# First norms of the second stage spread over three slots, and the last accumulating store held back until the last transposes have landed

### What does this kernel compute?

```python
xn = layernorm(x)                                   # no gain or bias
# attention branch, a gated linear scan over the sequence
y = rmsnorm(xn) * gamma
q, kv, a = split(y @ w_qkva.T)                      # 3 x 1024
out_attn = q * scan(lambda s, t: sigmoid(a_t) * s + kv_t)
# feed-forward branch, 1024 -> 4096 -> 1024, ternary weights, int8-like inputs
h = layernorm(xn, ln1_g, ln1_b)
h = bitlinear(h, w1, b1)                            # rows scaled by 127/absmax and rounded,
h = gelu(h)                                         # weights scaled by 1/mean|w|, rounded to -1, 0, 1
h = layernorm(h, ln2_g, ln2_b)
h = bitlinear(h, w2, b2)
return x + out_attn + h
```

### Which lines change?

The first norm is split into two functions: `ln1_affine`, which needs the loaded gain and bias, and `ln1_absmax`. Tile 0's whole norm moves from the end of slot 58 into slot 57, ahead of that slot's weight roundings, together with the wait for the loads of gain and bias. Tile 1's affine part goes to the end of slot 58, its absolute maximum to the end of slot 59. ScalarE scales tile 0 in slot 58 (before: 59); tile 1 stays in slot 60. At the end, GpSimd's accumulating store of tile 30 also waits until the four transposes of tile 31 have landed.

```diff
--- before.py
+++ after.py
@@ -182,7 +182,7 @@
             else:
                 e.wait_ge(s_xl[n % 4], 16 * (n // 4))
 
-        def ln1_scales(v, n):
+        def ln1_affine(v, n):
 
             r = n % 2
             x_ready(v, n)
@@ -195,6 +195,10 @@
             v.drain()
             v.scalar_tensor_tensor(U1[:, r, :], U1[:, r, :], ST_E[:, n:n + 1], BL1[:, :], A.mult, A.add)
             v.drain()
+
+        def ln1_absmax(v, n):
+
+            r = n % 2
             v.reduce_max(TL[:, 0:1], U1[:, r, :], axis=AX, apply_absolute_value=True)
             v.drain()
             v.tensor_scalar(TL[:, 1:2], TL[:, 0:1], 1e-5, 1.0 / 127.0, A.max, A.mult)
@@ -202,6 +206,11 @@
             v.reciprocal(ST_S1[:, n:n + 1], TL[:, 1:2])
             v.tensor_scalar(ST_D1[:, n:n + 1], TL[:, 1:2], SW[:, 1:2], None, A.mult)
             v.drain().then_inc(s_vd, 1)
+
+        def ln1_scales(v, n):
+
+            ln1_affine(v, n)
+            ln1_absmax(v, n)
 
         def ln1_quant(v, n):
 
@@ -464,6 +473,9 @@
                     v.tensor_tensor(AF[:, s % 2, :], PS[3 * (s % 2) + 2][:, :], KS[:, s % 2, :],
                                     A.mult).then_inc(s_mul, 1)
                     v.tensor_copy(STATE[:, j:j + 1], KS[:, s % 2, 511:512])
+                    if s == 57:
+                        v.wait_ge(s_g1l, 16 * 6)
+                        ln1_scales(v, 0)
                     for k in range(96, 128):
                         if job_slot(k) == s:
                             round_item(k)
@@ -499,10 +511,10 @@
                             mean_scale(w)
                     if s == 60 or s == 61:
                         ln1_quant(v, s - 60)
-                    if s == 58 or s == 59:
-                        if s == 58:
-                            v.wait_ge(s_g1l, 16 * 6)
-                        ln1_scales(v, s - 58)
+                    if s == 58:
+                        ln1_affine(v, 1)
+                    if s == 59:
+                        ln1_absmax(v, 1)
 
             def a_scalar(sc):
                 sc.wait_ge(s_const, 1)
@@ -583,8 +595,8 @@
                                 sum_item(k)
                         elif job_slot(k) + (1 if k >= 96 else 0) == s:
                             sign_item(k)
-                    if s == 59 or s == 60:
-                        act_r1(sc, s - 59)
+                    if s == 58 or s == 60:
+                        act_r1(sc, (s - 58) // 2)
                 sc.activation(SCR[:, :], CST[:, 0:1], ACT.Gelu)
                 atb(NSLOT - 1)
 
@@ -671,6 +683,9 @@
 
                 def accumulate(n):
                     g.wait_ge(s_of, n + 1)
+                    if n == NTL - 2:
+                        for c in range(4):
+                            g.wait_ge(s_qt[c], 16 * NTL)
                     g.wait_ge(s_xo[n % 4], 16 * (n // 4 + 1))
                     g.dma_start(rows(out_h, n), OUTF[:, n % 2, :], accum_op=A.add).then_inc(s_acc[n % 2], 16)
 
```

### What did one profiled run look like?

One profiled execution on the slowest core, in us unless ns is written; L12 is line 12 of the kernel. 1 busy time (PEld: TensorE's weight loads), 2 busy tenths in 40 slices (PEclk: granted clock), 3 DMA queues, 4 the chain that ended last, 5 costly groups with the idle time before them and its releaser, 6 DMA issues.

```text
span 1326.5 us, 20024 instructions; the slowest of 8 cores (1320.2 to 1326.5 us)
## 1 busy us (share of the span) xinstructions
PE 1272.3 (96%) x6113; PEld 570.2 (43%) x6148; DVE 1053.1 (79%) x1699; ACT 750.5 (57%) x1108; POOL 135.1 (10%) x230
## 2 busy tenths in 40 slices
PE   3999999998999999999999899999999999999997
PEld 2444444444434344444444344444444444444443
DVE  6876787768686887887888988888888888888773
ACT  3778677865766555545555455445555445555441
POOL 3030122101211000000100100000000000000000
PEclk9999999999999999999999999999999999999999
DMA  9999499936797567655566565564655575633445
GB/s 270 331 303 303 120 287 320 290 112 169 220 211 200 109 118 122 132 97 97 106 116 114 112 133 111 108 124 99 122 127 97 105 122 104 85 68 66 71 81 88
DMA packets 253403, 197.99 MB, mean 149 GB/s; under 512 B 211824, under 2 KB 220016, under 8 KB 253040
## 3 DMA queue, kind: packets, MB, share of 16 engines
q0 software_dynamic: 32096, 117.46, 34.5%
q1 hardware_dynamic: 221056, 78.97, 30.6%
q10 hardware_dynamic: 144, 0.26, 0.1%
HBM read 105.96 MB, written 41.42 MB: 111 GB/s over the span
## 4 chain that ended last, share of the span: by engine, by line
PE 77%; DVE 11%; DVEq 4%; issue 3%; DMA 3%; ACT 2%; SPq 1%; POOL 0%; ACTq 0%; POOLq 0%
PE pp L915 29%; PE p L945 29%; PE pa L638 15%; PE pp L911 1%; DVE u L770 1%; DMA qx2f<-qx 1%; DVE ks L460 1%; DVEq L462 1%; PE pt L600 1%; DVE bns L363 1%; DVE u L746 1%; DMA wst<-w 1%; DVEq L365 1%; DMA xb<-x 1%; DVE ta L774 1%
## 5 line engine op out<-in xcount | busy, mean ns | idle before, releaser
L915 PE MATMUL pp<-w1t,xf 128*128 128x512 fp8e4 x2048 | 454.7, 380 | 0.0
L945 PE MATMUL p<-w2f,qx2f 128*128 128x512 fp8e4 x1920 | 421.1, 380 | 4.4 <-DVE outf L800 3.6
L638 PE MATMUL pa<-xrf,wqt 128*128 128x512 bf16 x1501 | 341.4, 385 | 7.6 <-DVE ks L460 3.1
L845 ACT ACTIVATE h<-pp,st_d 128x1024 bf16<-128x1024 f32 x128 | 142.5, 1113 | 286.9 <-PE pp L915 286.2
L915 PEld LDWEIGHTS pp<-w1t,xf 128*128 128x128 bf16 x2048 | 195.5, 98 | 242.3 <-issue 16.7
L945 PEld LDWEIGHTS p<-w2f,qx2f 128*128 128x128 bf16 x1920 | 188.2, 98 | 232.6 <-issue 7.6
L638 PEld LDWEIGHTS pa<-xrf,wqt 128*128 128x128 bf16 x1536 | 150.8, 99 | 186.6 <-issue 17.0
L862 ACT ACTIVATE qx2o<-u,cst,st_s 128x1024 f16<-128x1024 f32 x128 | 148.1, 1227 | 115.4 <-DVEq L780 115.4
L746 DVE SCALAR_TENSOR_TENSOR u<-h,ta,g 128x1024 f32<-128x1024 bf16 (+1 forms) x95 | 151.6, 1650 | 6.8 <-ACT qx2o L862 6.4
L854 ACT ACTIVATE sqj<-h 128x1024 bf16<-128x1024 bf16 x128 | 135.3, 1057 | 19.2 <-ACT h L845 0.9
L770 DVE SCALAR_TENSOR_TENSOR u<-u,ta,bl 128x4096 f32<-128x4096 f32 x32 | 143.5, 4484 | 2.8 <-issue 0.4
(11 more groups left out here) (122 smaller groups left out, 881.0 us busy)
## 6 DMA issues: line engine op xcount, KB each, us to landing
wst<-w POOLq DMA_DIRECT2D x44, 512.0 KB, 7.5
xb<-x SPq DMA_DIRECT2D x36, 512.0 KB, 8.8
w2f<-w POOLq DMA_DIRECT2D x32, 512.0 KB, 12.8
out<-xb POOLq DMA_DIRECT2D x31, 512.0 KB, 7.5
out<-outf POOLq DMA_DIRECT2D x31, 512.0 KB, 7.2
xb<-x POOLq DMA_DIRECT2D x28, 512.0 KB, 5.0
at_scr<-atb SPq DMA_DIRECT2D x16, 512.0 KB, 8.5
u<-w POOLq DMA_DIRECT2D x14, 512.0 KB, 7.9
```

Source lines behind the costliest of these rows:

```text
L638: mm = t.matmul(PS[3 * (s % 2) + q][:, :], WQT[:, 3 * j + q, c, :], XRF[:, i % 2, c, :], start=(c == 0), stop=(c == 7))
L845: sc.activation(H1[:, r, 1024 * c:1024 * (c + 1)], PP[g % 3][:, :], ACT.Gelu, scale=ST_D1[:, n:n + 1], accum_out=GT[:, r, 0, c:c + 1]).the ...
L915: mm = t.matmul(o[h], XF1[:, r, k, :], W1T[:, k, 1024 * c + 512 * h:1024 * c + 512 * (h + 1)], start=False, stop=(k == 7))
L945: mm = t.matmul(P[:, 512 * h:512 * (h + 1)], QX2F[:, r, k, :], W2T[:, k, 512 * h:512 * (h + 1)], start=(k == 0), stop=(k == 31))
```

### What were the times without the change?

| what | value |
|---|---|
| time, median of 3 runs | 1327.03 us (1326.71 to 1327.75) |
| the profiled execution, slowest core's span | 1326.5 us (the cores: 1320.2 to 1326.5) |
| TensorE matmul busy | 1272.3 us, 96% of the span |
| VectorE, ScalarE, GpSimd busy | 1053.1, 750.5, 135.1 us |
| a 512 KB weight load into the buffers, issue to landing, median | 7.5 us |
| an accumulating store of 512 KB, issue to landing, median | 7.2 us |

### What was expected?

The prediction took TensorE, 96% busy, to bound the kernel, with VectorE setting the pace at the seam. Seam +0.3 us and end -1.0 us summed to about -0.7 us: 1326.3 us, range 1323.6 to 1328.8.

### What happened to the run time?

Slower: a run takes 1.0% more time than it did.

The changed kernel takes 1342.46 us (median of 5 runs, 1337.78 to 1344.49), the kernel before 1326.77 us on the same chip: a ratio of 1.0103, 95% interval 1.0085 to 1.0121 (the quotient of the two medians, 1.0118, lies inside it). It is 1% slower. The runs also spread more on this chip, 6.7 us against 1.0 us, and from run to run another core is the slowest.

The account below looks back on a forecast made before the run.

Parts of the forecast that it names:

- most likely no change: Whole kernel: time within 0.2% of before, chance 0.58, against faster 0.24 and slower 0.18.
- VectorE would idle some 6.3 us for the bias: Slot 57: VectorE, free at 357.5 us, waits for the bias, landing at about 363.9; before, 3.0 us and smaller load waits.
- VectorE would be about where it was by slot 60: Slot 60: VectorE perhaps 0.8 us later; TensorE's 2.9 us wait cut into two or three of about the same sum.
- the waits for weight loads would go: Before slot 60: VectorE's smaller waits for weight loads vanish, as the loads land while it waits for the bias.
- The seam, put at +0.3 us: From stage A to stage B: net cost +0.3 us, between -1.5 and +2.5 us.
- The way to the other side: Slot 57 roundings some 11 us late delay weight loads, last roundings and first Gelu by 3 us: 1329.5 us; slower, 0.18.
- a wait that goes at the seam is worth about its length: Seam or end: TensorE runs tile after tile behind the seam, so removing a wait gains about its length, no more.
- the wait at the end would give 1 us on the slowest core: Last transposes: holding back the accumulating store removes at most about 2 us on the worst core, -1.0 us for the slowest.

### Why was the prediction wrong?

The prediction was 1326.3 us, within 1323.6 to 1328.8 us, most likely no change; measured were 1342.46 us, 1.03% more than before (0.85 to 1.21%).

The main cause: the change puts two weight roundings of slot 57 behind an early wait for the loaded bias and a 4.7 us norm. GpSimd may issue the next weight loads only when the signs of those chunks are done, so these loads go out about 10 us later (371.33 us in place of 361.64 us on core 1). The DMA engines move nothing for some 7 us, and then four 512 KB weight loads and the 1 MB gain of the second norm are issued within 6 us. The two loads behind the gain land in 12.1 and 14.7 us, and slot 60, the fourth from the end of stage A, waits 3.8 and 2.9 us for them. TensorE starves for 6.0 us and comes back at a granted clock of 0.50. Three runs show it from three sides. With the roundings put ahead of the wait and the norm, all else as changed, the kernel took 1.0007 times the time before (0.9997 to 1.0017). With the 1 MB load alone moved behind the weight loads it took 1.0014 times (0.9994 to 1.0033). And the kernel before, with nothing changed but the weight loads and the gain held back (GpSimd waited 14.4 us before them, in place of 3.0 us), took 1.0088 times (1.0059 to 1.0117); there VectorE also waited 3.7 and 1.1 us for two loads ahead of the gain, which were late by their issue alone.

Point by point:

- That VectorE would idle some 6.3 us for the bias, in place of 3.0 us and some smaller waits for weight loads: the wait for the bias was sized rightly, 6.72 us on core 1 and 5.1 to 6.8 us over all cores.
- That VectorE would be about where it was by slot 60, perhaps 0.8 us later, with TensorE's one wait cut into two or three of the same sum: this held up to there: the scan of slot 60 starts at 381.88 us on core 1, at 381.15 us before, and TensorE had waited 2.98 and 0.96 us, against 2.88 us.
- That the waits for weight loads would go, since the loads land meanwhile: this is the step that failed. It is true of the loads that had been issued, and it forgot those not issued yet: while VectorE waits, nothing releases new ones. The waits move from slot 58 to slot 60 and grow from 2.6 and 1.1 us to 3.8 and 2.9 us on core 1, with little slack behind them. The seam, put at +0.3 us, cost 9.9 us on this core by the first matmul of stage B, and 2.5 to 11.0 us over the eight cores.
- The way to the other side, that roundings put off by 11 us release their loads so late that the last roundings and the first Gelu come 3 us later, at 1329.5 us: that was the right mechanism at a fifth of its size (the median rose by 15.7 us), and held for a side case. How the 3 us were worked out is not said; the only landing time that the prediction gives is 7.5 us, and the two loads behind the 1 MB gain took 12.1 and 14.7 us on core 1 (10.4 and 10.3 us before the change, when they were issued early enough). It also left out what follows: TensorE's slow matmuls (16 in 6.49 us, in place of 3.61) and tile 0's transposes, which come behind the late roundings, so that stage B waits 1.78 us for them on core 1 and up to 3.7 us on others.
- That a wait that goes at the seam is worth about its length: no wait went, but the waits that came cost more than theirs. On core 1 TensorE's waits grew by 8.8 us, and by the first matmul of the second tile it was 11.6 us late; the rest we put down to matmuls at the lower clock.
- That the wait at the end would give 1 us on the slowest core: this was right in sign and about in size. The kernel before, with only that wait added, took 0.9989 times the time before (0.9979 to 0.9999). The changed kernel without that wait took 1.009 times (1.007 to 1.011), not distinguishable from the changed kernel itself.

How much of the loss is the wait for the bias, and how much the norm? With a norm that needs no loaded gain and bias in that place the kernel took 1.0026 times the time before (1.0014 to 1.0038): about three quarters of the loss went with the wait. The rest is put down to the norm's own 4.7 us ahead of the roundings, since with the roundings first it was gone.

What stays open: why the changed kernel's time spread so much (6.7 us, against 1.0 us before), with another core the slowest each time. In the profiled execution one core had lost 2.5 us and another 11.0 us by the first matmul of stage B, and the time is that of the slowest of eight; that would fit, but what decides it is not shown. The changed kernel without the wait at the end, timed later, spread 3.1 us on a chip where the kernel before spread 5.7 us, so the spread may belong to the chip as much as to the change.

### What carries over to other kernels?

Before an instruction is moved ahead of others on an engine, ask what the ones behind it release, and follow that to the queue that refills their buffers: a delay that the engine makes up for can still turn into an idle DMA queue, a burst, and a late landing several steps on. Size a load's landing in such a burst from what is issued ahead of it on the same queue, not from its median; a large load that is needed late belongs behind the small ones that are needed soon (with the 1 MB gain put last, the changed kernel took 1.0014 times the time before, in place of 1.0103; whether it would help the kernel before was not tried). And when a new wait is put in, put ahead of it all the work that other engines wait for.

### What did the runs show of the hardware?

A 512 KB weight load's landing depended on what was issued ahead of it on GpSimd's queue. On core 1 of the changed kernel the first load behind the idle stretch landed in 4.1 us, and the two behind the 1 MB load in 12.1 and 14.7 us; on core 1 of the kernel with the 1 MB load moved away the same two landed in 5.2 and 5.4 us, 7 to 9 us sooner. In the kernel before, behind the same 1 MB load but issued earlier, they took 10.4 and 10.3 us.

The DMA transpose of tile 0's rows landed in 9.2 us on core 1 of the changed kernel; the transposes of tiles 0 and 1 took 6.2 and 4.9 us on this core before, and those of the second matrix in the last tiles 3.3 us in the median. Weight loads were under way at the seam in both kernels, so why the one took 9.2 us is not shown.

TensorE's granted clock on core 1 of the changed kernel was 1.00 while it was busy up to 388 us, and 0.50 (1.2 GHz) from 394 to 400 us, behind a wait of 6.01 us; 16 matmuls took 6.49 us there, in place of 3.61 us on a core that had waited 0.98 us.
